# Attention of row tiles 4 and 5 as pairs of 64x64 quadrants in a graph attention kernel

## The diff under test

Row tiles 4 and 5 go through `attend_pair` as well, once for C22 (behind product P5) and once for C12 (behind the first chunk of column 2 of the last product). Quadrants leave the result with its rows permuted: one result bank holds the first graph of both tiles of a pair, the other the second graph of both, so their residual rows are loaded and stored in two parts of 64 partitions each. Only two chunks of C22 are still split into high and low, and VectorE's order is moved to suit.

```diff
-        V_SLOTS = 4
-        attn_part = place("attn_part", [P, 2, 4, P], f32r, 0)
+        V_SLOTS = 2
+        attn_part = place("attn_part", [P, 2, 2, P], f32r, 0)
...
-        SPLITS = [(C22, t) for t in range(T)]
-
-        PAIRED_ROWS = 4
+        SPLITS = [(C22, 2), (C22, 3)]
+
+        PAIRED_ROWS = 6
...
@@ attend_pair
                 if e == 0:
                     pe.wait_ge(c11_ready, chunks(V))
                     pe.wait_ge(attn_ready, 2)
+                elif e < 2 * T:
+                    pe.wait_ge(added, e + 1 - 3)
                 else:
-                    pe.wait_ge(added, e + 1 - 3)
+                    pe.wait_ge(added, e + 1 - 2)
                 if b == C21:
                     pe.wait_ge(c21_ready, chunks(V - 1, t + 1))
+                elif b != C11:
+                    pe.wait_ge({C22: c22_ready, C12: c12_ready}[b], chunks(V, t + 1))
...
@@ last_product, behind the passes of chunk c of column o
                     if c == 1 and o < 2:
                         attend(C22, o + 2)
-                    if c == 2 and o > 0:
-                        attend(C12, o - 1)
+                    if c == 0 and o == 2:
+                        attend_pair(C12, 0)
...
@@ order of the products
                     elif (w, k, o) == (V, P5, 0):
                         attend_pair(C21, 0)
                         attend_pair(C21, 2)
-                    elif (w, k) == (V, P5) and o >= 2:
-                        attend(C22, o - 2)
+                    elif (w, k, o) == (V, P5, C - 1):
+                        attend_pair(C22, 0)
...
@@ ScalarE
-            for t in range(3):
-                high_v(C22, t)
+            high_v(C22, 2)
             normalise(0)
             high_v(C22, 3)
...
@@ VectorE
             variance(1)
-            residual_add(C22, 0)
             shift_rows(0)
...
-            residual_add(C22, 1)
+            for t in range(2):
+                residual_add(C22, t)
             for t in range(2):
                 row_stats(C22, t)
...
             add_chunk(V, C12, 0)
             residual_add(C22, 3)
-            residual_add(C12, 0)
             add_chunk(V, C12, 1)
+            row_stats(C22, 3)
+            lift(last_stats[:, 2, 2:3])
+            for t in range(2):
+                residual_add(C12, t)
             row_stats(C12, 0)
             variance(T)
-            row_stats(C22, 3)
-            lift(last_stats[:, 2, 2:3])
-            residual_add(C12, 1)
             add_chunk(V, C12, 2)
-            shift_rows(T)
             row_stats(C12, 1)
             variance(T + 1)
+            shift_rows(T)
             residual_add(C12, 2)
...
@@ GpSimd
-            for t in range(2):
-                low_v(t)
-            root(0)
-            low_v(2)
-            for t in range(1, ROW_TILES):
+            for t in range(ROW_TILES):
                 root(t)
-                if t == 3:
-                    low_v(3)
+                if t in (0, 3):
+                    low_v(t // 3)
```

## The program it belongs to

```python
output = x @ weight                       # V,  1024 x 1024
q = x @ wq
k = x @ wk
alpha = einsum('bno,bmo->bnm', q, k)      # 64 x 64 for each graph
alpha = maximum(alpha, 0) * (adj != 0)
alpha = softmax(alpha, axis=1)
x = layernorm(x + einsum('bnm,bmo->bno', alpha, output), axis=-1)   # over 1024 features
```

## Baseline

| | us |
|---|---|
| median of 3 runs | 269.72 |
| the three runs | 269.11, 269.72, 295.58 |
| the profiled execution's own time | 269.14 |
| its span, from the first to the last instruction | 267.4 |
| TensorE matmul busy in the span | 259.0 (97%) |
| VectorE busy | 158.5 (59%) |
| ScalarE busy | 90.5 (34%) |
| GpSimd busy | 13.8 (5%) |
| share of TensorE in the chain that ended last | 79% |

### One profiled run, no edit

One profiled execution on the slowest core, in us unless ns is written; L12 is line 12 of the kernel. 1 busy time (PEld: TensorE's weight loads), 2 busy tenths in 40 slices (PEclk: granted clock), 3 DMA queues, 4 the chain that ended last, 5 costly groups with the idle time before them and its releaser, 6 DMA issues.

```text
span 267.4 us, 3282 instructions; the slowest of 8 cores (265.5 to 267.4 us)
## 1 busy us (share of the span) xinstructions
PE 259.0 (97%) x1378; PEld 210.6 (79%) x1378; DVE 158.5 (59%) x171; ACT 90.5 (34%) x96; POOL 13.8 (5%) x20
## 2 busy tenths in 40 slices
PE   8999999999999999999999999999999999999990
PEld 6878887888888888888888878788888688688760
DVE  0445999999847849532030545277862707199782
ACT  1548037450443202215154020315043333406232
POOL 0000000000000000000000100000040000037010
PEclk9999999999999999999999999999999999999996
DMA  6999950040422530003041314002250503403716
GB/s 83 239 324 347 363 216 0 2 157 1 157 70 89 184 130 2 0 1 125 34 157 22 137 20 179 0 2 67 89 146 18 153 10 146 144 17 78 235 78 238
DMA packets 6046, 29.83 MB, mean 112 GB/s; under 512 B 784, under 2 KB 912, under 8 KB 3728
## 3 DMA queue, kind: packets, MB, share of 16 engines
q1 hardware_dynamic: 5888, 29.47, 34.1%
q10 hardware_dynamic: 144, 0.16, 0.2%
HBM read 25.43 MB, written 4.19 MB: 111 GB/s over the span
## 4 chain that ended last, share of the span: by engine, by line
PE 79%; DVE 7%; DMA 6%; SPq 2%; issue 1%; ACT 1%; POOLq 0%; POOL 0%; DVEq 0%
PE psum L323 73%; DMA x_raw<-x_t 6%; PE psum L355 3%; DVE w_raw L656 3%; DVE x_op L656 2%; PE psum L374 1%; SPq L257 1%; PE psum L388 1%; PE psum L396 1%; DVE t_raw L653 1%; DVE x_sum L656 1%; SPq L248 1%; DVE k_s_lo L656 1%; ACT x_op L530 1%; SPq L253 0%
## 5 line engine op out<-in xcount | busy, mean ns | idle before, releaser
L323 PE MATMUL psum<-x_op,w_hi 128*128 128x512 f32 (+1 forms) x452 | 139.0, 389 | 0.2 <-DVE x_op L656 0.2
L323 PEld LDWEIGHTS psum<-x_op,w_hi 128*128 128x128 f32 x452 | 83.8, 188 | 18.7 <-DVE x_op L656 1.5
L323 PE MATMUL psum<-w_hi,x_op 128*128 128x512 f32 (+1 forms) x240 | 71.5, 382 | 0.0
L530 ACT ACTIVATE w_hi<-w_raw 128x2048 fp32r<-128x2048 f32 (+1 forms) x23 | 38.7, 1689 | 87.2 <-PE psum L323 61.6
L656 DVE TENSOR_TENSOR w_lo<-w_raw,w_hi 128x2048 fp32r<-128x2048 f32 x17 | 38.9, 2290 | 47.4 <-ACT w_hi L530 47.0
L323 PE MATMUL psum<-x_op,w_lo 128*128 128x512 f32 x160 | 62.3, 389 | 0.0
L323 PEld LDWEIGHTS psum<-w_hi,x_op 128*128 128x128 f32 x240 | 44.0, 188 | 11.1 <-issue 3.1
L323 PE MATMUL psum<-w_lo,x_op 128*128 128x512 f32 (+1 forms) x120 | 45.0, 375 | 0.0
L323 PEld LDWEIGHTS psum<-x_op,w_lo 128*128 128x128 f32 x160 | 30.0, 188 | 6.2
L323 PEld LDWEIGHTS psum<-w_lo,x_op 128*128 128x128 f32 x120 | 22.6, 188 | 4.1
L656 DVE TENSOR_TENSOR w_raw<-w_raw,w_raw 128x2048 f32<-128x2048 f32 x9 | 20.6, 2287 | 0.2
(11 more groups left out here) (62 smaller groups left out, 161.7 us busy)
## 6 DMA issues: line engine op xcount, KB each, us to landing
w_raw<-w_q SPq DMA_DIRECT2D x5, 1024.0 KB, 5.5
w_raw<-w_v SPq DMA_DIRECT2D x5, 1024.0 KB, 5.4
w_raw<-w_k SPq DMA_DIRECT2D x4, 1024.0 KB, 17.0
x_raw<-x_t SPq DMA_DIRECT2D x2, 1024.0 KB, 21.7
rows<-x SPq DMA_DIRECT2D x8, 256.0 KB, 4.5
rows<-x SPq DMA_DIRECT2D x4, 512.0 KB, 4.7
out<-rows SPq DMA_DIRECT2D x8, 256.0 KB, 3.7
out<-rows SPq DMA_DIRECT2D x3, 512.0 KB, 3.2
```

The costliest lines, as they stand in the source:

```text
L323: step = nc.tensor.matmul(dst[:, cols], left, right, start=first and (wp, xp) == PASSES[0], stop=last and (wp, xp) == PASSES[-1], skip_gro ...
L530: return nc.scalar.activation(dst, src, ACT.Copy)
```

## Timing with the edit

Run time stayed within half a per cent, up by 0.34%.

| | before | changed |
|---|---|---|
| median, us | 269.65 (10 runs) | 270.21 (10 runs) |
| undisturbed runs, us | 268.37 to 269.93 | 269.45 to 270.73 |
| ratio, 95% interval | | 1.0034 [1.002, 1.0048] |
| span of the profiled execution, us | 267.4 | 268.5 |

The kernel became slower by 0.34%, about 0.9 us, where about 0.85 us less was forecast. The interval leaves out 1, so the sign is wrong and not only the size. Two of the ten runs before, 295.58 and 300.12 us, were disturbed: they count in the median of the table but not in the ratio, and the medians of the undisturbed runs are 269.50 and 270.21 us.

A forecast was written before the change was run, and what follows sets the result against it. TensorE was taken to bound the kernel between 225 and 257 us. Saving 1.20 us less a new wait of 0.36 us gave about 0.85 us less: 268.6 us, range 267.9 to 269.5 us.

The forecast's parts named there:

- splitting loads and stores into parts lies off the path: tiles 4 and 5 leave before tiles 6 and 7: Loads and stores of row tiles 4 and 5: moving them in parts was claimed to add no time.
- The saving on TensorE: Row tiles 4 and 5: two quadrant calls (1.88 us) replace four steps (3.08 us) on TensorE's chain, saving 1.20 us.
- The new wait of TensorE for VectorE's addition: Before the C12 pair in column 2 of the last product: TensorE waits about 0.36 us for column 1 of V.
- The way to a slower kernel that the prediction named: VectorE, packed behind the late pair, reaches the last column's addition about 1 us late: 269.9 us, no separate chance given.

## Looking back

### Why the prediction was wrong

The prediction was about 0.85 us less (268.6 us, 267.9 to 269.5), and 0.9 us more by the ratio was measured (270.21 us, ratio 1.0034 [1.002, 1.0048]). The main cause of the slowdown is that the output rows of tiles 4 and 5 are stored in parts of 64 partitions in the last 6 us. With the permuted stores of these two tiles replaced by whole ones of 128 partitions (which leaves their graphs in each other's places in the output), and the rest of the change kept, the kernel took 268.84 us at a ratio of 0.9987 [0.9973, 1.0002], 1.3 us less than the changed kernel by the ratios.

- **The step that failed: "splitting loads and stores into parts lies off the path: tiles 4 and 5 leave before tiles 6 and 7".** They are issued earlier, but all stores share the 16 DMA engines, and the last ones wait behind the bytes of tiles 4 and 5. From 258 to 260 us these engines moved 409 GB/s while busy before the change and 208 GB/s with it, and from 262 to 264 us they were busy all the time, before 0.66 of it. The issues took longer as well: SyncE needed 1.63 us to issue the first part of tile 5, in place of 0.34 us for the whole tile, and the engines stood nearly idle (a share of 0.09) from 261.2 to 261.7 us. The last two stores landed 4.4 and 5.0 us after their issue in place of 2.6 and 3.6, and the end of the span moved from 4.1 to 5.5 us behind the end of arithmetic.
- **The split by partitions is the reason, not the number of transfers.** The kernel before with parts of 64 partitions for the same two tiles took 269.94 us (1.0023 [1.0011, 1.0035]); with as many transfers of the same size, cut by columns over 128 partitions, it took 269.34 us (1.0012 [0.9998, 1.0025]) and each landed in 2.6 in place of 3.4 us. The intervals of these two times overlap, so it is the landing times and rates that separate them. The Trainium skill, page "SBUF — State Buffer", section "Door 1: The DMA port swizzle", states that partitions 0 to 63 reach 8 of the 16 DMA ports and 64 to 127 the other 8, with an asymptote of about 218 GB/s in place of 436. The 208 and 409 GB/s of the traces agree with that, but only for the first half of a tile's bytes. The second half passed at 357 GB/s while the engines were busy, above 218, though both parts have 64 partitions, and here the measurement decides. So a tile in two parts took about 2.2 us to pass, against 1.3 us whole, and not twice as long. Every pair was issued with partitions 0 to 63 first, so no run shows whether it is the place or the order that makes the first bytes slow.
- **Half of the loss is not fully explained.** In the kernel before, the parts cost 0.6 to 0.7 us (0.3 to 0.9 us by the interval), in the changed one 1.3 us. Tile 4's first store has 5.0 in place of 5.8 us until the arithmetic ends, since its residual addition comes later in the new order, and tile 5 follows 1.55 in place of 2.37 us behind it, less than the 2.2 us that a tile in parts takes to pass. With that spacing issues of a part took up to 1.96 us, and up to 1.18 us in the kernel before with parts. That closer stores and slower issues make the difference is argued from the traces and was not run alone. Close stores of whole tiles cost nothing that shows: that is the kernel of 268.84 us.
- **The saving on TensorE was there but over-estimated: a mis-sized term.** A call of quadrants was priced at 0.94 us, half of two calls that stand together (1.88 us). Each call that stands alone between products takes 1.02 us until the next product starts (242.76 to 243.78 us for C22, 251.76 to 252.78 us for C12), and of the first three matmuls behind it the last starts 0.57 us after the first in place of 0.45 us: 1.14 us a call, 0.40 us more for two. Behind the two calls that stand together the three matmuls are 0.57 us apart too, so by the same count that pair costs 2.00 us, 1.00 us a call. Of the 0.40 us, 0.12 us is this delay that the price left out, and 0.28 us is what it costs to stand alone. The Trainium skill, page "TensorEngine Tiling (Array Packing)", section "Key Properties", states that a change of the tiling mode drains TensorE. The longer lone calls are in line with it, as two calls side by side change the mode once in and once out and two lone ones twice; no run shows that this is the cause.
- **The new wait of TensorE for VectorE's addition was right in kind and size.** Forecast 0.36 us; the C12 pair should follow the last matmul before it by 0.23 us, at 251.40 us, and starts at 251.76 us. But it isn't a sum that can be had back. With whole stores and the pair one chunk later the kernel took 268.65 against 268.84 us, with intervals that overlap, and VectorE's additions and statistics came last on the chain.
- **The arithmetic then closes.** 1.20 us saved by the steps, less 0.40 us for lone calls and 0.36 us of waiting, is 0.44 us. The trace shows 0.42 us less arithmetic, and the kernel with whole stores 0.37 us less by the medians (268.84 against 269.21 us), though the interval of its ratio holds 1. In the profiles the span ends 1.4 us later behind the arithmetic (5.5 in place of 4.1 us); less 0.42 us that is 1.0 us, near the measured slowdown of 0.9 us.

The way to a slower kernel that the prediction named, VectorE late at the last column, was not what happened: the addition of the last half column starts 0.02 us behind the last matmul of the product. The loss came from the stores, which were put down as free. That the 269.9 us named for that way lies near the measured 270.21 us is a coincidence.

### What to carry to other kernels

A layout that saves time on the matrix engine may be paid for where the result leaves: before the forecast, look at how many partitions each store of the last microseconds covers and whether the DMA engines are through when the last tile is ready. Here earlier row tiles were stored in such parts already, so the rate (202 GB/s while busy for the first half of row tile 0's bytes) could be read from the trace of the kernel before. A transfer that is off the path by its issue can still delay the last one, so its price is the engines' time and not only its own landing. A short step in another tiling mode is priced from one that stands alone between the same neighbours, not from two that stand together.

### What the runs showed that was not expected

- Of a tile stored in two parts of 64 partitions, the first half of the bytes passed at half the rate, 194 to 205 GB/s while the DMA engines were busy on the eight cores, and the second half at 323 to 359 GB/s. From 128 partitions it was 409 GB/s (374 GB/s when cut by columns).
- Both parts of a tile were issued by one queue one behind the other, and together they didn't reach the rate of the whole: 0.52 MB took about 2.2 us, against 1.3 us. Parts of 64 partitions are no substitute for one transfer over 128.
- Issuing slowed too. One part of tile 5 took 1.63 us to issue, and the next to last store (360 KB) held SyncE's queue for

```profile
L307 SPq DMA_DIRECT2D out<-rows x1: 1007/1007/1007, 262.9 to 262.9; - x1
```

that is 1007 ns (minimum, median and maximum of one), and before

```profile
L307 SPq DMA_DIRECT2D out<-rows x1: 333/333/333, 263.2 to 263.2; - x1
```

333 ns.
